# A graph network on one core: eleven panels of attention, another order within a slot, and one block behind the build

**Profiler page.** How to read it: one execution, slowest core, us unless ns; L and a number is a source line. 1 busy time by engine, 2 the same in 40 slices (tenths; PEclk the granted TensorE clock), 3 DMA queues, 4 the chain that set the end, 5 groups by cost and what they waited for, 6 DMA issues and landing times. The chain is left out here.

```text
span 1696.6 us, 24065 instructions
## 1 busy us (share of the span) xinstructions
PE 1167.3 (69%) x7928; PEld 793.8 (47%) x7929; DVE 987.1 (58%) x2048; ACT 801.6 (47%) x1924; POOL 883.2 (52%) x841
## 2 busy tenths in 40 slices
PE   2566667566776667777887888888417757757970
PEld 1455454444544554454554555645314445536330
DVE  5876666655666566675888787877360010033448
ACT  0566556655676557776655555566100000003650
POOL 6777777777777777777777777720200010010000
PEclk8699878977889779996999999999658988875995
DMA  4343333333333333333333233220218868820000
GB/s 88 79 103 102 92 97 80 96 92 84 79 90 96 87 79 94 82 97 80 79 96 97 78 78 79 76 61 1 90 73 362 349 262 345 351 87 1 1 0 19
DMA packets 158904, 181.80 MB, mean 107 GB/s; under 512 B 128772, under 2 KB 131187, under 8 KB 155956
## 3 DMA queue, kind: packets, MB, share of 16 engines
q1 hardware_dynamic: 130066, 151.51, 27.5%
q0 software_dynamic: 26464, 28.43, 7.2%
q10 hardware_dynamic: 2242, 0.21, 0.1%
HBM read 138.27 MB, written 41.81 MB: 106 GB/s over the span
## 5 line engine op out<-in xcount | busy, mean ns | idle before, releaser
L328 POOL DMA_INDIRECT rows_b<-in_x,src_idx x806 | 835.1, 1036 | 254.1 <-issue 245.3
L1352 PE MATMUL ps<-hot_key,hot_p 128*128 128x225 f16 x2112 | 312.1, 313 | 0.0
L1221 ACT ACTIVATE hot_p<-hot_p,w_lo 128x128 f16<-128x128 f16 x768 | 238.2, 388 | 104.8 <-DVE hot_p L1485 104.6
L1352 PEld LDWEIGHTS ps<-hot_key,hot_p 128*128 128x128 f16 x2112 | 239.6, 115 | 59.3 <-issue 11.8
L1717 PE MATMUL ps<-wm,nodes 128*128 128x288 f16 x1100 | 172.4, 325 | 101.6 <-PEq L763 51.7
L1335 PE MATMUL ps<-hot_key,hot_p 128*128 128x225 f16 x1056 | 169.8, 310 | 103.4 <-ACT arena L1211 95.8
L1505 DVE TENSOR_TENSOR w_out<-ps,w_out 128x450 f16<-128x450 f32 x176 | 110.0, 625 | 223.0 <-ACT w_out L1215 222.9
L1433 PE MATMUL ps<-sc,v_one 128*65 128x512 f32 (+4 forms) x444 | 159.6, 484 | 82.4 <-DVE sc L1588 63.1
L1335 PEld LDWEIGHTS ps<-hot_key,hot_p 128*128 128x128 f16 x1056 | 110.4, 111 | 188.8 <-issue 166.6
L1717 PEld LDWEIGHTS ps<-wm,nodes 128*128 128x128 f16 x1100 | 116.4, 107 | 157.2 <-DMA wm<-weight_matrix 55.3
L1490 DVE TENSOR_TENSOR hot_key<-iota_key,key_two 128x678 f16<-128x678 f16 x352 | 180.7, 513 | 12.1
(11 more groups left out here) (260 smaller groups left out, 1364.4 us busy)
## 6 DMA issues: line engine op xcount, KB each, us to landing
wm<-weight_matrix SPq DMA_DIRECT2D x22, 3600.0 KB, 12.2
weight_matrix<-w_out SPq DMA_DIRECT2D x88, 450.0 KB, 3.1
attr_b<-in_edge_attr SPq DMA_DIRECT2D x89, 288.0 KB
rows_b<-in_x,src_idx POOLq DMA_INDIRECT x806
x<-in_x SPq DMA_DIRECT2D x1, 768.0 KB
out<-x SPq DMA_DIRECT2D x2, 384.0 KB
dst_rel_d<-arena SPq DMA_DIRECT2D x1, 448.0 KB
arena<-in_src SPq DMA_DIRECT2D x1, 384.0 KB
```

Source lines behind the costliest of these rows:

```text
L328: pool.indirect_dma_start(rows_b[:, g % RB, j, :], None, ins["x"], bass.IndirectOffsetOnAxis(ap=src_idx[:, t:t + 1], axis=0)).then_inc(gat ...
L1221: last = nc.scalar.activation(hot_p[:, u % HOT, 2, j, :], hot_p[:, u % HOT, 0, j, :], ACT.Copy, scale=w_lo[:, u * UT + j:u * UT + j + 1])
L1352: mm = pe.matmul(into, lhsT=hot_p[:, u % HOT, part, i * BT + j, :], rhs=cols, start=(j == 0 and part == 1), stop=(j == BT - 1 and part == 2))
```

**Starting point.**

- time, median of three (lowest to highest): 1697.78 us (1696.63 to 1700.47)
- profiled execution: time, span: 1698.59 us, 1696.6 us
- busy, share of the span: PE 69%, PEld 47%, DVE 58%, ACT 47%, POOL 52%
- mean granted TensorE clock: 0.848
- DMA: 181.80 MB, mean 107 GB/s

**Computes.**

```python
x = layernorm(x + relu(W @ ((1 + eps) * x + segment_sum(relu(x[src] + edge_attr), dst)) + b))   # L0
qk, v = x @ qk_w.T + qk_b, x @ v_w.T + v_b                                                       # L1
e = exp(clip(sum(qk[dst] * qk[src], -1) / 8, -5, 5))
a = (segment_sum(e[:, None] * v[src], dst) / segment_sum(e, dst)[:, None]) @ o_w.T + o_b
x = layernorm(x + layernorm(a + x) * ln_g + ln_b)
h1 = norm2 * segment_sum(w[:, None] * (x * norm2)[src], dst)                                     # L2, weighted by edge
h2 = norm2 * segment_sum(w[:, None] * (h1 * norm2)[src], dst)
x = layernorm(x + (x + h1 + h2) / 3)
low  = relu(W_self x)      + mean over edges of (relu(W_neigh x) * norm3)[src]                   # L3
high = relu(W_self_high x) - mean over edges of (relu(W_neigh_high x) * norm3)[src]
idn  = relu(W_id x)
x = layernorm(x + 3 * (att0 * low + att1 * high + att2 * idn))   # att: softmax of sigmoids of three logits
```

**Modification.** There are three parts. The panels: eleven instead of nine, with other places and dependencies in the buffer `qk_lh`; the last panel is two chunks, with a last block of columns of 192 instead of 64. By the program's step list there are 160 steps instead of 161 and 53 runs instead of 42; 35 steps instead of 41 lie behind the last unit (15424 columns instead of 19904). The order within a slot: ScalarE takes the counts ahead of its exponentials and multiplies the low halves at the slot's end, and a panel's stages are taken earlier in a slot on ScalarE, TensorE and VectorE. And everything behind the build is one block: the bodies of the blocks are called one after the other, engines wait for each other's semaphores, the general way's parts lie in one branch at each joint, and meet there by a semaphore (`meet`). With it the first two weight blocks are loaded at the start of L1's end (the scratch tensor `y3` no longer lies in the second buffer), GpSimd's additions go to VectorE, and GpSimd's clearing of `agg` is done in the general way alone.

```diff
-PANELS = ((0, 4), (4, 8), (8, 12), (12, 16), (16, 19), (19, 21), (21, 23), (23, 24), (24, 25))
-
-LH_AT = (0, 512, 0, 512, 0, 512, 768, 384, 0)
-LH_AFTER = (-1, -1, 0, 1, 2, 3, 3, 2, 4)
+PANELS = ((0, 4), (4, 8), (8, 12), (12, 14), (14, 16), (16, 18), (18, 20), (20, 21), (21, 22), (22, 23), (23, 25))
+
+LH_AT = (0, 512, 0, 512, 768, 0, 256, 512, 640, 768, 0)
+LH_AFTER = (-1, -1, 0, 1, 1, 2, 2, 3, 3, 4, 5)
...
-LAST_W = 64
+LAST_W = P + 64
...
                     for u in range(SLOTS):
                         g = u // 2
-                        if u + 2 < LATE:
-                            times_lo(u + 2)
                         for n in begun(u):
                             if n not in BY_DVE:
                                 clamp(n)
+                        if u < UNITS:
+                            take_counts(u)
                         for n in begun(u):
                             exponential(n)
+                        for p in panels_at(u, 2):
+                            upper_qk(p)
                         if u < UNITS:
-                            take(u)
+                            take_upper(u)
+                        for p in panels_at(u, 1):
+                            take_turned(p)
                         if u % 2 == 0 and g < NG:
                             relu(g)
                         if u % 2 == 1 and g < NG:
                             take_sums(g)
+                        if u + 2 < LATE:
+                            times_lo(u + 2)
                         for p in panels_at(u, 0):
                             root(p)
-                        for p in panels_at(u, 1):
-                            take_turned(p)
-                        for p in panels_at(u, 2):
-                            upper_qk(p)
...
                             weights(u)
+                        for p in panels_at(u, 1):
+                            turn(p)
                         if u % 2 == 1 and g < NG:
                             sums(g)
-                        for p in panels_at(u, 1):
-                            turn(p)
...
                             normalize(p)
+                        for p in panels_at(u, 3):
+                            take_values(p)
...
-                        for p in panels_at(u, 3):
-                            take_values(p)
                         for n in begun(u):
                             if n in BY_DVE:
                                 clip(n)
+                        for p in panels_at(u, 2):
+                            lower_qk(p)
...
-                        for p in panels_at(u, 2):
-                            lower_qk(p)
...
+        def l1_dve(dve, link):
...
+            dve.tensor_tensor(h01[:, :, :], x[:, :, :], over_chunks(rows[:, R_OB, :]), ALU.add).then_inc(biased, 1)
+            dve.tensor_tensor(y2[:, :, :], x[:, :, :], over_chunks(rows[:, R_LNB, :]), ALU.add).then_inc(biased, 1)
+            dve.wait_ge(biased, 2)
+            dve.wait_ge(mm1, 1)
...
+            @block.sync
+            def _(sp):
+                with when(sp, GENERAL):
...
+                with when(sp, USUAL):
+                    load_weights(sp, 0, 0)
+                    load_weights(sp, 0, 1)
+                for done in build_sems:
+                    sp.sem_clear(done)
+                sp.sem_inc(build_cleared, 1)
...
             @block.tensor
             def _(pe):
+                with when(pe, GENERAL):
+                    for part in general_l1:
+                        part.pe(pe)
+                        meet(pe)
+                l1_pe(pe)
+                pe.wait_ge(build_cleared, 1)
+                with when(pe, GENERAL):
...
+                with when(pe, USUAL):
+                    weighted_pe(pe, 0)
+                halves_by_node(pe, 0, turned2)
...
+                with when(pe, USUAL):
+                    weighted_pe(pe, 1)
+                halves_by_node(pe, 1, turned3)
+                l3_pe(pe)
...
+                with when(pe, USUAL):
+                    neighbours_pe(pe)
+                end_pe(pe)
```

More of the change, by code:

```diff
@@ L753, in again @@
             return spare.pop() if spare else sem(name)
+        build_sems = []
         pass_sems = {}
@@ L760, in pass_sem, with clear_pass_sems, idle, meet @@
             return pass_sems[name]
[L762 to L768, removed]
+        def clear_pass_sems(sp):
+            for s in pass_sems.values():
+                sp.sem_clear(s)
+        Part = namedtuple("Part", "sp act pool pe dve")
+        met, meetings = sem("general_met"), {}
+        def idle(eng):
+            pass
+        def meet(eng):
+            meetings[eng.engine] = 5 + (meetings[eng.engine] if eng.engine in meetings else 0)
+            eng.drain()
+            eng.sem_inc(met, 1)
+            eng.wait_ge(met, meetings[eng.engine])
         gathered_rows = [sem(f"general_gathered{k}") for k in range(U)]
@@ L793, in window_sums @@
                 return ps[0:out_rows, (b % 2) * G * P:(b % 2 + 1) * G * P]
[L795 to L911, removed]
-                                window = agg[0:out_rows, bass.ds(bases[j], P)]
-                                add = dve.tensor_tensor(window, window, window_sums(k)[:, j * P:(j + 1) * P], ALU.add)
-                                if j < tiles - 1:
-                                    add.then_inc(added, 1)
-                                    dve.wait_ge(added, g * (G - 1) + (j + 1))
-                            add.then_inc(agg_free, 1)
-                            dve.wait_ge(agg_free, g + 3)
-                        prepare(0, 0, 0)
-                        with dve.Fori(0, ROUNDS) as r:
-                            for k in range(U):
-                                g = r * U + k
-                                k1 = (k + 1) % U
-                                prepare(g + 1, k1, r + (k + 1) // U)
-                                accumulate(g, k, G)
-                        accumulate(GROUPS - 1, 0, LAST_TILES)
@@ new lines, in on_act, with relu_group @@
+            def on_act(act):
+                if not with_attr:
+                    return
+                act.sem_inc(msg_in, U)
+                def relu_group(g, k):
+                    act.wait_ge(summed, g + 1)
+                    act.wait_ge(mm_done, g + 1)
+                    nc.scalar.activation(msg[:, k, :, 0:D], attr[:, k, :, :], ACT.Relu).then_inc(relu_in, 1)
+                    act.wait_ge(relu_in, g + 1)
+                    nc.scalar.copy(msg[:, k, :, D + 1:D + 2],
+                                   weight[:, bass.ds(g * G, G)].unsqueeze(2)).then_inc(msg_in, 1)
+                with act.Fori(0, ROUNDS) as r:
+                    for k in range(U):
+                        relu_group(r * U + k, k)
+                relu_group(GROUPS - 1, 0)
@@ new lines, in on_pe, with products @@
+            def on_pe(pe):
+                pe.sem_inc(mm_done, 3)
+                def products(g, k, r, tiles):
+                    if with_attr:
+                        pe.wait_ge(msg_in, g + 1 + U)
+                    else:
+                        pe.wait_ge(gathered[k], before(k, passes) + (r + 1) * 16 * G)
+                    pe.wait_ge(onehot_in, g + 1)
+                    pe.wait_ge(agg_free, g + 1)
+                    for j in range(tiles):
+                        mm = pe.matmul(window_sums(k)[:, j * P:(j + 1) * P], lhsT=lhs[:, k, j, 0:out_rows],
+                                       rhs=onehot[:, k, j, :], start=True, stop=True)
+                    mm.then_inc(mm_done, 1)
+                with pe.Fori(0, ROUNDS) as r:
+                    for k in range(U):
+                        products(r * U + k, k, r, G)
+                products(GROUPS - 1, 0, ROUNDS, LAST_TILES)
@@ new lines, in on_pe, with turn, score, products @@
+            def on_pe(pe):
+                pe.sem_inc(mm_done, 3)
+                def turn(g, k, r):
+                    pe.wait_ge(gathered[k], before(k, passes) + (r + 1) * 16 * G)
+                    pe.wait_ge(src_t_in, g + 1)
+                    for j in range(G):
+                        t = pe.transpose(ps_t[:, j * P:(j + 1) * P], rows_g[:, k, j, 0:P], ident[:, :])
+                    t.then_inc(t_done, 1)
+                def score(g):
+                    _, bases = nc.values_load_multi_w_load_instructions(
+                        first_dst[0:1, bass.ds(g * G, G)], engines=PE_ONLY, min_val=0,
+                        max_val=NODES - 1, skip_runtime_bounds_check_because=IN_RANGE)
+                    pe.wait_ge(src_t_in, g + 2)
+                    pe.wait_ge(clipped, g + 1)
+                    for j in range(G):
+                        mm = pe.matmul(ps_s[:, j * P:(j + 1) * P], lhsT=src_t[:, j, :],
+                                       rhs=qk_t[:, bass.ds(bases[j], P)], start=True, stop=True)
+                    mm.then_inc(s_done, 1)
+                def products(g, k, tiles):
+                    pe.wait_ge(probs_in, g + 1)
+                    pe.wait_ge(agg_free, g + 1)
```

(165 more changed lines are left out.)

1106 lines of the change are left out of this document (513 added, 593 removed).

**Effect.** Run time went down by 2.9%.

The changed kernel takes 1649.44 us, median of four (1640.19 to 1651.90), against 1697.2 us: a ratio of 0.9707, 95% interval 0.9665 to 0.9749. The profiled execution has a span of 1638.4 us, 58.2 us less than the profiled one of before, so some 10 us of what the two traces differ by belongs to these two executions and not to the change.

A forecast was written before the change was run, and what follows sets the result against it. GpSimd's gathers were taken to set the pace up to about 1118 us, followed by empty blocks and weighted passes; savings of 12 + 13 + 2 + 12 + 6 + 2 = 47 us turn 1697.8 into about 1651 us, between 1636 and 1668.

The forecast's parts named there:

- Joints: Empty blocks behind the build, -13 us; the same boundaries before the weighted passes, the neighbours' products and the end, -12 us.
- The way named for a slower kernel: Jumps over general code, not barriers, cost the 17.72 us and recur at five joints: about 1706 us; slower at 0.03.
- Behind the last gather: After the last unit: 35 score steps instead of 41, 13 of them 384 columns wide, counted as -12 us.
- The step that failed: Until about 1118 us gathers set the pace; panels and slot order act on what follows the last unit.
- Early load of the second weight block: Weighted passes: loading during normalization hides about half of a 12.2 us block landing, -6 us.
- Additions moved off GpSimd: GpSimd's additions go to VectorE: -2 us at its first operation behind the build, -2 us ahead of pass two.

**Why the prediction was right, and where it was right by other means.**

The forecast was 1651 us against 1649.44 us measured, 47 us less against 47.8 us. The main cause of the result is the joints behind the build: with everything behind it in one block, and panels and slot order as before, the kernel took 1655.1 us against 1693.15 us on the same chip (interval of the ratio 0.9730 to 0.9829). Its trace places 26 us of that at the joints, at the same places as in the changed kernel, and with panels and order changed but the blocks left separate the pause behind the build stayed at 18.24 us. The second cause is the new order within a slot: added to the one block, with nine panels, it took the time from 1655.1 to 1641.8 us (four times each, at least 1652.5 and at most 1648.9). The eleven panels and the early load gave nothing that can be measured in time.

**Joints (forecast 13 us behind the build and 12 us at the others): right.** The pause from the build's last VectorE operation to the next went from 17.72 to 5.18 us, 12.5 us less. Ahead of pass one it went from 3.8 to 0.0 us, ahead of pass two from 4.2 to 0.1, ahead of the neighbours' products from 4.6 to 1.5, and TensorE's at their end from 1.74 to 0.57: 12.1 us. The way named for a slower kernel, that jumps over the longer general code would be paid again at each joint, did not come; that engines take the jumps while they would wait for another one anyway is likely and not shown.

**Behind the last gather (forecast 12 us, by fewer and narrower score steps): right size, incomplete mechanism.** The stretch from the last gather to the build's end went from 78.9 to 65.9 us, 13.0 less. It has two parts, a lag (how far VectorE's last addition of gathered rows lies behind the last gather) and a tail (from that addition to the end). The forecast's mechanism is there, in the tail: 50.5 or 50.6 us in every run with eleven panels, 59.7 to 62.6 us with nine. (By the program's steps fifteen of the 35 are 384 columns wide and not thirteen, which hardly moves the estimate.) The step that failed held that panels and order act only on what follows the last unit, and that the order might cost or give a few us. With the new order the lag was 3.0 us with nine panels, and 12.1 us (two runs) to 15.3 us with eleven: what the panels save in the tail they lose in the lag, and the stretch was 62.7 us with nine panels and 62.7, 62.8 and 65.9 us with eleven. Putting the nine panels back into the changed kernel left the ratio where it was, 0.9698 (0.9642 to 0.9753) against 0.9707. The likely reason, not tested further, is that the steps moved ahead of the last unit hold the loop up.

What made up for that lag is the order. With nine panels it took the lag from 11.1 to 3.0 us and the stretch from 72.1 to 62.7 us. With eleven, putting ScalarE's six multiplications back ahead of the counts brought the stretch to 71.2 us, and putting the panels' stages back to their late places to 69.3 us; the times of these two do not differ clearly from the changed kernel's. These are single traces, and two traces of one build differed by 3 to 7 us in the stretch (65.9 and 62.8 us; 78.9 and 72.1 us), so the size of the order's share is uncertain, and part of the 13.0 us may be that the trace of the kernel before was a long one. How the order shortens the lag is open too. TensorE's wait for ScalarE's copy of the counts fell from 89.2 to 7.9 us in total and VectorE's wait for gathers rose from 35.9 to 99.4 us, so time saved in a slot went into waiting for GpSimd; but these totals do not tell the lag at the loop's end. It was 15.3 us with 99.4 us of such waiting and 11.1 us with 32.4, and with the late stages the wait for the counts stayed at 10.9 us while the lag was 18.8.

**Early load of the second weight block (forecast 6 us): wrong, nothing.** The forecast priced the transfer and not the buffer. With two buffers the third block's transfer waits for the first block's matmuls, and in the changed kernel the queue idles from pass one's start at 1228.01 to 1237.15. Those 9.1 us are nearly the 10 us that the transfer of one block takes when the queue runs through (nine blocks from 1237.15 to 1330.30). Pass one was 110.0 us before and 111.4 us after; with only that load put back late it was 106.8 us, and the kernel took 1637.0 us, a ratio of 0.9691 (0.9645 to 0.9737), not clearly different.

**Additions moved off GpSimd (forecast 2 us and 2 us): half.** VectorE's operation that ran beside GpSimd's addition went from 3.80 to 1.82 us, as forecast. The Trainium skill, page "SBUF — State Buffer", section "SBUF: two separate sides", says that VectorE and GpSimd share one pair of ports under an exclusive lock; the trace agrees, 3.80 us beside GpSimd's addition and 1.82 us without. The other 2 us did not appear: the first product's 50 matmuls took 10.90 us before and 10.93 us after, and they end that stage, not VectorE's first operation.

**What the sum left out.** The terms that held come to about 40 us (24.6 at the joints, 13.0 behind the last gather, 2.0 of the additions), so the agreement of 47 with 47.8 is partly luck. The parts do not add up in time either: the one block alone gave 38 us with only 26 at the joints, the panels and the order alone gave 30 us, and all together 47.8 us. What the first two have in common beyond their places is a build that ends earlier in the trace: by 9.2 us with the one block alone, with the same work in it, and with panels and order alone partly because the gathers themselves took 822.1 us instead of 835.1. Why is open. Of the 58.2 us by which the two profiled executions differ, 10.4 us are L3's products, where TensorE's granted clock was 0.51 in one and 0.99 in the other. That is no part of the change that could be shown: of the five other kernels with the one block, whose code there is the same, three took 47.3 us in L3 and two 37 us.

**What to carry to other kernels.**

Where one engine sets the pace, read how far the others lie behind its last piece of work: time saved in the loop counts as far as it shortens that lag, and work moved from behind the end into the loop can lengthen the lag by as much as it shortens the tail (here 9 to 12 us each way). Before pricing an earlier load, ask which buffer the next load then waits for. Empty blocks are not free (here 17.7 us at one place): look for pauses that every engine spends at the same place, and count them. And before reading a gain of a few microseconds out of two traces, see how far two traces of unchanged code lie apart.

**What the runs showed of the hardware that was not expected.**

The granted clock in L3's stretch. Windows of the kernel before (columns: busy us and instructions of PE, PEld, DVE, ACT and POOL, granted clock, DMA):

```profile
1507.00:1513.30 6.30, 5.77 (x50) 5.66 (x50) 0.00 (x1) 0.03 (x1) 2.76 (x1) 1.00 0.00 0
1513.30:1536.00 22.70, 7.42 (x39) 6.23 (x40) 15.67 (x17) 4.35 (x9) 2.87 (x1) 0.62 0.00 1
1536.00:1560.50 24.50, 22.74 (x88) 22.45 (x86) 10.80 (x32) 9.25 (x19) 0.00 (x0) 0.51 0.00 0
```

and of the kernel after, in the same places:

```profile
1464.00:1470.00 6.00, 5.79 (x50) 5.66 (x50) 0.04 (x1) 0.00 (x0) 0.02 (x1) 1.00 0.00 0
1470.00:1492.00 22.00, 6.72 (x35) 5.59 (x36) 15.63 (x17) 4.17 (x9) 2.74 (x1) 0.61 0.00 1
1492.00:1506.80 14.80, 12.48 (x92) 12.29 (x90) 10.81 (x32) 8.76 (x20) 0.73 (x1) 0.99 0.00 1
```

What TensorE did ahead of the last window is nearly alike: full clock, then some 22 us with 7 us of work. Yet the products then ran at the lower of the two levels (1.2 GHz) in one execution and at the higher (2.4 GHz) in the other, and since VectorE waits for each of them the stretch is 47.2 or 36.8 us. Over eight traces, one of each kernel measured here, it was 47 us in five, the kernel before among them, and 37 us in three, the changed kernel among them. The six kernels with everything behind the build in one block have the same code for L3 and are split three to three, so that code does not decide it; whether anything else in a kernel leans it one way stays open. The Trainium skill, page "TensorE: Matmul & The Clock Gate", section "Part 1: The HAM clock gate (the "warmup" mystery)", says that the clock follows how busy TensorE has been and has just these two levels; the traces agree on the levels, and do not show why executions with nearly the same work ahead differ.
